# An embedding tower's first half looks up five features and gathers the rest, with tables in rooms of their own, indices by tile and the last reads on three queues

## The diff under test

In the first half only the first five entries of `LF` are looked up; features 1, 7, 9 and 13 are gathered for tiles 0 and 1 (`FIRST_BATCHES`, six batches and 21 features to a tile). The nine tables are still split, the last four beside the first lookups, for the halves after. Three rooms in a new buffer, `stage`, are added, which shares its memory with `z_hi`, `z_lo`, `h_hi` and `h_lo`; the weights arrive there. The indices of tile t + 3 are loaded when tile t's first round of products is reached, where before tiles 2 to 15 came in one transfer. "S" of the half before stands ahead of the last round of products of a half's first tile, where before it stood behind it. The last tile's nine bands are read by three queues (SyncE, GpSimd, ScalarE), three each, where before two queues had five and four.

```diff
-LOOKS = HALVES * NL
+FIRST = 5
+LOOKS = [(0, f) for f in LF[:FIRST]] + [(h, f) for h in range(1, HALVES) for f in LF]
+ROOM_OF = {7: 5, 8: 6}
+BEFORE_WEIGHTS = 4
+UPPER_AT = {(0, 0): [2], (1, 0): [3], (1, 1): [4], (2, 0): [5], (3, 0): [6], (3, 1): [7], (4, 1): [8]}
+LOWER_AT = {(0, 0): [1], (1, 0): [2], (1, 1): [3], (2, 1): [4], (3, 0): [5], (4, 0): [6, 7, 8]}
+FIRST_BATCHES = [(0, 3, 6, 9), (12, 15, 18, 21), (16, 19, 22, 25), (11, 14, 17, 20), (1, 4, 7), (13, 24)]
 BATCHES = [(0, 3, 6), (12, 15, 18, 21), (16, 19, 22, 25), (11, 14, 17, 20), (4, 24)]
+def tile_batches(t):
+    return FIRST_BATCHES if t < HALF else BATCHES
-LAST_SP, LAST_POOL = BANDS[0::2], BANDS[1::2]
+LAST_SP, LAST_POOL, LAST_ACT = BANDS[0::3], BANDS[1::3], BANDS[2::3]
 def first_steps():
-    turns = iter([("T", 0, b) for b in range(NB)])
-    for n in range(2 * NL):
-        yield ("L", *divmod(n, 2))
-        if n >= 7 and n % 2 == 1:
-            step = next(turns, None)
-            if step:
-                yield step
-    yield from turns
+    for n in range(FIRST):
+        yield "L", n, 0
+        if n == FIRST - 1:
+            yield "T", 0, n
+        yield "L", n, 1
+        yield "T", 0, n + n // (FIRST - 1)
 def half_steps(h):
     for r in range(ROUNDS):
+        if h > 0 and r == ROUNDS - 1:
+            for t in range(KZ):
+                yield "S", h - 1, t
         yield "G", a, r
-    if h > 0:
-        for t in range(KZ):
-            yield "S", h - 1, t
+    yield from looks
     yield from mlp(L30)
...
+        with ExitStack() as start:
+            stage = sb("stage", [P, (2 * K1 + 2 * N1) * HS], F32, start)
-        arriving = [x[0:LP, i * room:(i + 1) * room] for x in (early, late) for i in range(2)]
-        w1z_in = late[:, 0:KZ * H1].rearrange("p (c n) -> p c n", c=KZ)
+        arriving = [x[0:LP, i * room:(i + 1) * room] for x, i in
+                    ((early, 0), (early, 1), (stage, 0), (stage, 1), (stage, 2), (late, 0), (late, 1), (late, 0), (late, 1))]
+        w1z_in = stage[:, 0:KZ * H1].rearrange("p (c n) -> p c n", c=KZ)
...
             def load_table(i):
-                if i >= len(arriving):
-                    sp.wait_ge(s_table_lo, i - len(arriving) + 1)
+                if i in ROOM_OF:
+                    sp.wait_ge(s_table_lo, ROOM_OF[i] + 1)
...
+            load_idx(sp, 2)
+            for v in range(FIRST + 1, FIRST + IDS):
+                next_ids(sp, v)
             load_dense(sp, 0)
-            sp.dma_start(idx[:, 2:TILES, :], ids[2 * P:B, :].rearrange("(t p) f -> p t f", p=P)).then_inc(s_idx[2], 16)
-            sp.wait_ge(s_table_lo, LATE_TABLES)
+            sp.wait_ge(s_table_lo, BEFORE_WEIGHTS + 1)
...
+                if kind == "G" and i == 0 and n + 3 < TILES:
+                    sp.wait_ge(s_turned, batch_no(n, 0) + 1)
+                    sp.sem_inc(s_load_open, 1)
+                    load_idx(sp, n + 3)
...
                 elif kind == "S":
+                    if n == HALVES - 1 and i == 0:
+                        open_pairs(act, TILES - 1)
+                        lay_out_pairs(act, TILES - 1, LAST_ACT, s_pairs[1])
                     upper_part(n, i)
```

## The program it belongs to

```python
e = jnp.stack([tbl_0[ids[:, 0]], ..., tbl_25[ids[:, 25]]], axis=1)   # 2048 x 26 x 128
combined = jnp.concatenate([e, r_dense_x[:, None, :]], axis=1)       # 2048 x 27 x 128
interact = jnp.einsum('bfd,bgd->bfg', combined, combined)
z = interact[:, _TRIU_I, _TRIU_J]                                    # 2048 x 351
h = jnp.concatenate([z, r_dense_x], axis=1)                          # 2048 x 479
h = jnp.maximum(h @ W_top1 + b_top1, 0.0)                            # 512
h = jnp.maximum(h @ W_top2 + b_top2, 0.0)                            # 256
y = h @ W_top3                                                       # 1
```

## Baseline

| | before |
|---|---|
| time, median of three | 436.71 us |
| the profiled execution's own time | 437.6 us |
| its span in the trace | 435.8 us |
| TensorE matmul, busy | 378.8 us (87%) |
| TensorE weight load, busy | 360.7 us (83%) |
| VectorE, busy | 236.6 us (54%) |
| ScalarE, busy | 191.8 us (44%) |
| GpSimd, busy | 271.9 us (62%) |
| DMA | 44.21 MB, mean 101 GB/s |

### Its profile

How to read it: one execution, slowest core, us unless ns; L and a number is a source line. 1 busy time by engine, 2 the same in 40 slices (tenths; PEclk the granted TensorE clock), 3 DMA queues, 4 the chain that set the end, 5 groups by cost and what they waited for, 6 DMA issues and landing times.

```text
span 435.8 us, 8704 instructions
## 1 busy us (share of the span) xinstructions
PE 378.8 (87%) x3184; PEld 360.7 (83%) x3184; DVE 236.6 (54%) x719; ACT 191.8 (44%) x437; POOL 271.9 (62%) x286
## 2 busy tenths in 40 slices
PE   0657778898999999999999999999999999988637
PEld 0656677898999899989999899989998999887536
DVE  3978837562756455673567366736666456511011
ACT  2333353245453555345443554355444554455313
POOL 6777704757577766777477757775677757770120
PEclk9988889899999999999999999999999999999959
DMA  7788703544344443344343334443334434331110
GB/s 169 197 214 193 231 10 91 108 97 96 94 94 110 101 115 85 92 112 111 76 110 101 98 91 107 104 105 99 85 92 120 111 74 108 91 85 30 33 19 0
DMA packets 36339, 44.21 MB, mean 101 GB/s; under 512 B 18351, under 2 KB 28913, under 8 KB 36298
## 3 DMA queue, kind: packets, MB, share of 16 engines
q1 hardware_dynamic: 27178, 25.55, 21.3%
q0 software_dynamic: 9120, 18.11, 19.8%
HBM read 38.08 MB, written 5.55 MB: 100 GB/s over the span
## 4 chain that ended last, share of the span: by engine, by line
PE 74%; DMA 8%; ACT 5%; DVE 5%; SPq 3%; issue 3%; POOL 1%; POOLq 0%; ACTq 0%; DVEq 0%
PE look_ps L456 30%; PE gram_ps L472 22%; PE shared_ps L480 6%; PE shared_ps L481 5%; PE shared_ps L482 5%; DMA gram<-in_tbl 5%; PE turn_ps L440 5%; DVE masks L675 4%; ACT xt L579 2%; SPq L326 2%; PE shared_ps L510 2%; DMA products<-gram 1%; DVE z_lo L662 1%; DMA pairs<-products 1%; ACT table_hi L545 1%
## 5 line engine op out<-in xcount | busy, mean ns | idle before, releaser
L422 POOL DMA_INDIRECT rows<-in_tbl,idx x272 | 266.4, 980 | 123.1 <-issue 80.8
L675 DVE TENSOR_SCALAR masks<-ids_b,row_no 125x256 fp32r<-125x256 int32 x640 | 195.8, 372 | 72.7 <-PE look_ps L456 59.8
L456 PE MATMUL look_ps<-masks,table_hi 125*128 125x256 f32 x640 | 173.1, 303 | 32.9 <-DVE masks L675 15.9
L456 PE MATMUL look_ps<-masks,table_lo 125*128 125x256 f32 x640 | 163.8, 289 | 0.0
L456 PEld LDWEIGHTS look_ps<-masks,table_hi 125*128 125x128 f32 x640 | 125.9, 197 | 40.3 <-issue 27.9
L456 PEld LDWEIGHTS look_ps<-masks,table_lo 125*128 125x128 f32 x640 | 126.3, 197 | 0.0
L472 PE MATMUL gram_ps<-xt 128*104 128x104 f32 x1024 | 103.2, 259 | 4.5 <-ACT gram L591 2.4
L472 PEld LDWEIGHTS gram_ps<-xt 128*104 128x104 f32 x1024 | 100.1, 175 | 8.4 <-ACT xt L569 5.0
L591 ACT COPY gram<-gram_ps 104x832 f32<-104x832 f32 x64 | 54.5, 852 | 72.5 <-PE gram_ps L472 71.9
L569 ACT COPY xt<-turn_ps 128x512 f32<-128x512 f32 (+2 forms) x80 | 42.1, 527 | 31.8 <-PE turn_ps L440 30.3
L480 PE MATMUL shared_ps<-z_hi,w_hi 128*128 128x256 f32 x128 | 38.1, 298 | 14.9 <-DVE z_lo L662 14.9
(11 more groups left out here) (35 smaller groups left out, 188.5 us busy)
## 6 DMA issues: line engine op xcount, KB each, us to landing
ids_b<-in_ids_t SPq DMA_DIRECT2D x72, 125.0 KB
products<-gram SPq DMA_DIRECT2D x62, 84.5 KB
rows<-in_tbl,idx POOLq DMA_INDIRECT x272
gram<-in_tbl SPq DMA_DIRECT2D x3, 448.0 KB
gram<-in_tbl SPq DMA_DIRECT2D x2, 560.0 KB
xt<-in_tbl SPq DMA_DIRECT2D x2, 560.0 KB
dense_x<-in_dense_t SPq DMA_DIRECT2D x8, 128.0 KB, 2.4
xt<-in_tbl SPq DMA_DIRECT2D x2, 448.0 KB
```

The costliest lines, as they stand in the source:

```text
L422: pool.indirect_dma_start(rows[:, m % RING, k, :], None, tables[f], bass.IndirectOffsetOnAxis(ap=idx[:, t, f:f + 1], axis=0),).then_inc(s_ ...
L456: last = nc.tensor.matmul(look_ps[:, 0:HS], (table_hi, table_lo)[part][:, table_at[f] + e * PART[f] + k, :], masks[:, e, k, :], start=firs ...
L675: last = nc.vector.tensor_scalar(masks[:, e, k, :], ids_b[:, v % IDS, :], row_no[:, row_kind[LOOKED[f]], at:at + 1], None, ALU.is_equal)
```

## Expected

TensorE and GpSimd were taken to bound the stretches touched, with nearly nothing to gain from 101.3 to 381.4 us. 436.7 - 16 (start) - 0.5 (middle) - 1.2 (tail) = 419 us, range 412 to 426.

## On the chip

New time over old: 0.9904, so faster.

The changed kernel took 434.59 us (median of 15 runs, 431.3 to 438.52). The kernel before took 438.53 us beside it (15 runs, 434.97 to 443.05). The ratio is 0.9904, with a 95% interval of 0.9876 to 0.9932, so the change is 0.7 to 1.2% faster. The forecast was 419 us with a range of 412 to 426, and the measured time lies above that range. Runs of this kernel spread by 7 to 8 us, so a difference between single profiled executions is only read where several of them agree.

The account below looks back on a forecast made before the run.

Parts of the forecast that it names:

- the smallest term of the forecast: Between the halves: taking the first layer's input one round earlier saves 0.5 us in all.
- Start: Up to tile 2's products: they start near 85 us, not 101.3, a gain of 16 us.
- I put the first products at 41 us: Kernel start: 21 gathers end near 33 us, last table's copy precedes tile 0's last turn; first products at 41, not 53.52 us.
- way to a slower kernel: Start: seven tables at once hold back indices, gathers and dense columns; kernel ends near 440 us; slower given 0.02.
- Then the work for tiles 1 and 2 needs TensorE for 40 us: After the first products at 41 us: TensorE's work for tiles 1 and 2 takes 40 us, to 81 us.
- GpSimd's 15.0 us stop: Between 53.5 and 101.3 us: GpSimd stood still with its ring full; these 15 us were to go too.
- GpSimd's term of the forecast: Up to tile 2: GpSimd has 59 gathers, 22 more than at 54.7 us, at 1.25 us each, reaching 82 us.
- Middle: Rounds of the halves: first layer's input taken one round earlier, a fraction of a microsecond per half, 0.5 us in all.
- Tail: Last tile's band reads: three queues with three bands each take away about 1.2 us.
- the last read's landing (3.42 us): End of the kernel: this landing stays at 3.42 us, as do the writes (2.78 us).

## Looking back

### Why the prediction was wrong

The main cause of the measured gain is the smallest term of the forecast. Putting the split of the first layer's input ahead of the last round of products, alone on the kernel before, took 433.37 us beside 437.76 us (ratio 0.9886, 0.9816 to 0.9957). The whole change without it could not be told from the kernel before (0.9982, 0.9938 to 1.0026). The largest single cause of the missing gain that a run isolates, some 5 of 15 us, is one transfer of 128 KB: the dense columns of the first half, needed for the very first products, were requested behind all nine tables. TensorE stood for 9.7 us until they had landed and been copied. Requesting them at 9.7 us instead of 38.35 us brought the kernel to 427.02 us (ratio 0.9797, 0.9733 to 0.9860).

**Start: 16 us forecast, 1.4 us in the two traces.** Two steps failed.

- "I put the first products at 41 us": the forecast followed tables, gathers and casts, and left out the dense columns, though the diff showed their request behind the waits for the last two tables. They were asked for at 38.35 us, landed 10.62 us later, and the first products started at 49.87 us. The forecast had named a held-back dense transfer only in its way to a slower kernel. In the kernel before the same transfer had landed at 44.4 us, for products at 53.5 us, so that it set nothing there. With the dense columns early the first products started at 44.37 us, still 3.4 us past the forecast. What they followed then is the last table: its room comes free only when VectorE has formed the low part of the seventh, so it was requested at 36.4 us (before: 35.7 us), though seven tables no longer had to wait for a room, and ScalarE cast it from 42.39 us on, ahead of the copies of the dense columns and of tile 0's last turn. No run gave it a room of its own. The 21 gathers were not late: the last of them began at 29.9 us.
- "Then the work for tiles 1 and 2 needs TensorE for 40 us": that counted busy time and no waits. From tile 0's products to tile 2's the changed kernel needed 50.0 us, of which TensorE was busy 41.7 us. It waited 5.0 us in it for masks, because VectorE first had to subtract the weights that ScalarE had just copied (2.9 us and 3.5 us, one after the other). In the kernel before the same work lay under tile 0's products, and TensorE waited 2.4 us there, for a copy of products that stood behind ScalarE's part of it. Tile 0's products ran partly at the lower clock after the gap, 9.0 us instead of 6.1. With the dense columns early this stretch was still 93.01 - 44.37 = 48.6 us, though the products took 6.1 us again and TensorE was busy only 39.1 us of it: the wait for masks was 6.2 us, 1.3 us of it because ScalarE waited for the weights until 54.2 us, and 2.3 us more were waits for ScalarE's copies. With the weights split piece by piece besides, it was 49.1 us, but its products ran partly at the lower clock (8.9 us); the waits for masks were 4.0 us instead of 6.2 us. The time, 425.94 us (ratio 0.9743, 0.9680 to 0.9806), can't be told from that without the pieces, so no gain from spreading the split is shown, nor is it shown that there is none.

The gain at tile 2 was small in every trace with the changed kernel's start: its products began at 99.91, 98.25 and 98.62 us, and at 101.27 and 99.89 us in two traces with the old start. With the dense columns early they began at 93.01 and 94.63 us, where the forecast had 85. About 5 us of the missing 15 are the dense columns: 1.1% by the two ratios (0.9904 and 0.9797), and 3.6 to 6.9 us at tile 2 between the traces. The rest was seen only as those further waits: the last table, the split of the weights, and ids requested behind stores and reads. No run took them away together, so how much each is worth stays open.

GpSimd's 15.0 us stop was forecast to go altogether, and became stops of 6.0 and 3.0 us. The second one ended with a turn on TensorE; for the first the trace names nothing, but with the dense columns early, when the first turn of tile 1 began at 55.2 instead of 63.4 us, neither is left (no stop over 0.4 us), so both came from TensorE's late turns. GpSimd's term of the forecast held then: the 59th gather began at 83.28 us and ended by 84.3 us (forecast: 82 us). Tile 2's products started nearly 9 us later all the same, and TensorE waited for no gather. GpSimd did not set them.

**Middle: 0.5 us forecast, 2 to 4 us measured.** The mechanism was right and its size was off. The term was guessed as a fraction of a microsecond per half, and the trace of the kernel before had the number: TensorE waited 3.6 us in seven places for the low part of the first layer's input, 0.38 us in each of six halves and 1.33 us in the last, which has no lookups to cover the split. All of that went. The time fell by 4.4 us between the medians with this edit alone on the kernel before, and by 2.2 us (436.83 to 434.59 us) with it in the changed one. Without the earlier split the stretch from tile 2's products to tile 15's took 300.98 and 300.25 us; with it, 298.69, 298.46, 297.04, 295.89 and 295.19 us. The part in the last half is the same in every trace, 20.84 and 20.65 us without and 19.2 to 19.4 us with. The rest is not so regular: TensorE's waits for masks were 2.1 and 2.4 us in this stretch without the earlier split and 3.2 to 5.4 us with it. Part of the spread is ids that land late in one half or another. In the changed kernel one such transfer took 4.28 us and cost TensorE a wait of 1.5 us.

**Tail: 1.2 us forecast, nothing measured.** The forecast said that "the last read's landing (3.42 us)" would stay. It didn't: with three queues the last read was issued earlier and landed after 4.73 us. From the last copy of products to the first split it took 11.8 us with two queues, before and when put back, and 12.1 us with three. The Trainium skill ("DMA: Bandwidth & Descriptors", section "Issuing engines are not separate DMA queues") says that transfers started by several engines run on the same 16 DMA engines, and that starting them from more engines saves only the time of issuing. The trace agrees: issuing ended earlier, and the landing grew from 3.42 to 4.73 us.

### What to carry to other kernels

When a start is shortened by dropping its largest transfers, list every input of the first step that produces a result, the smallest too, and look where each stands in its queue: a small load that was early enough by over 5 us before (landed 44.4 us, used from 50.1 us) can be the last to arrive after, even without having moved in the program. An engine's busy time in a stretch is a floor and not a forecast for it (39 to 42 us busy in stretches of 49 to 50 us here); conversions that used to lie under other work must be placed again. For work that recurs in every round, add up the wait that the profile gives before calling it small, and look at the last round by itself: 3.6 us in seven places, 1.3 us of it in the last, made the whole measured gain, and the rebuilt start gave nothing that could be measured.

### What the runs showed of the hardware that was not expected

- A transfer of 128 KB took 10.62 us to land while the DMA engines were 84% busy (40 to 50 us, 231 GB/s). 1.5 MB of weights were requested in the same queue within 1.4 us behind it, and the last of them, 512 KB, landed 15.1 us after its request. In the kernel before, where the weights were requested 6.6 us behind it, the same 128 KB took 7.7 us to land; whether requests made behind a transfer slow it was not tried by itself. Later, transfers of 125 KB of ids took 3.6 and 4.3 us.
- The nine last reads of bands finished no sooner from three queues than from two: 12.0 to 12.1 us in four traces with three, 11.4 to 11.8 us in three with two.
- Tile 15's 64 products took 6.1 us in four traces and 7.5 to 7.7 us in the other three, at mean granted clocks of 1.00 and 0.78 to 0.80. These 1.4 to 1.6 us come and go between executions whose code for this stretch is the same.
- After TensorE had stood for most of the 10 us before, its clock was at the lower level: the first 24 of tile 0's products took 4.49 us, and 64 took 9.01 us, where 64 at the upper level take 6.13 us.
